# A two-layer transformer block with cross attention: new instruction lists, other pieces of the early loads, 29 chunks unsplit

### What does this kernel compute?

```python
# layer 0: hidden x (16,128,512), encoder ctx (16,128,512), 16 heads of 32
x = x + attention(LN(x) @ w_qkv + b_qkv, mask0) @ w_ao + b_ao            # g = 0
x = x + attention(q=LN(x) @ w_q, kv=ctx @ w_kv, mask1) @ w_co + b_co      # g = 1
x = x + gelu(LN(x) @ w1 + b1) @ w2 + b2                                   # m = 0
x = x + attention(q=LN(x) @ q_w, k=ctx @ k_w, v=ctx @ v_w, keys of mask_BxS2) @ cproj_w + cproj_b   # g = 2
x = x + gelu(LN(x) @ fc_w + fc_b) @ proj_w + proj_b                      # m = 1
def attention(q, k, v, mask):
    scores = jnp.einsum('bhqd,bhkd->bhqk', q, k) / jnp.sqrt(jnp.float32(HD))
    scores = scores * mask - 10000.0 * (1.0 - mask)
    probs = jax.nn.softmax(scores, axis=-1)
    return jnp.einsum('bhqk,bhkd->bhqd', probs, v)
```

### What does the change do?

The encoder is loaded in four pieces of 128 KB, each with a semaphore of its own, where it came in two of 256 KB. The three mask loads (one of them a broadcast of 256 bytes) become one load of 128 rows that lie ready side by side, and the bias rows lie in memory already repeated for 128 partitions (256 KB each), where one row was broadcast on the way. All four engines have new lists; the first batch is ahead of the second at the start, and one placeholder product of those before the first matrix product (D.100) now stands last. The list of whole chunks has 29 names instead of 28; all of K.1 is in it. The early loads have a new order.

```diff
 PE_ORDER = """
-Z.0.1.1 Z.0.1.0 D.100 Z.0.0.0 Z.0.0.1 D.102 D.103 q.0.0.1 q.0.0.3 q.0.0.2 q.0.0.0 K.0.1 K.0.0 K.0.3 K.0.2 V.0.0.1
...
+D.103 Z.0.0.1 Z.0.0.0 D.102 Z.0.1.1 Z.0.1.0 q.0.0.1 q.0.0.3 q.0.0.0 q.0.0.2 K.0.0 K.0.1 K.0.3 K.0.2 q.0.1.0 S.0.0
+q.0.1.3 V.0.0.2 V.0.0.0 q.0.1.2 q.0.1.1 V.0.1.2 V.0.0.3 T.0.0.0 S.0.1 V.0.1.3 V.0.0.1 T.0.0.3 V.0.1.1 T.0.0.2 V.0.1.0
+A.0.0.0 K.1.2 K.1.3 T.0.0.1 K.1.1 T.0.1.3 A.0.0.1 A.0.0.2 A.0.0.3 T.0.1.0 O.0.0.0 T.0.1.1 O.0.0.2 T.0.1.2 A.0.1.0
+A.0.1.3 A.0.1.1 O.0.0.1 O.0.0.3 A.0.1.2 K.1.0 O.0.1.0 O.0.1.1 Z.1.0.1 Z.1.0.0 O.0.1.3 O.0.1.2 q.1.0.2 q.1.0.3 q.1.0.1
...
+F.1.1.8 F.1.1.14 F.1.0.12 F.1.0.10 F.1.1.12 F.1.1.10 F.1.1.4 F.1.0.4 F.1.0.14 D.100
 """
...
 DVE_ORDER = """
-ST.0.1 ST.0.0 ZN.0.1 ZN.0.0 cw EZ.0.1.0 EZ.0.0.1 SH.0.1 SH.0.0 SL.0.1 SL.0.0 sK.0.1 sK.0.0 sK.0.3 sV.0.1 ms Eq.0.0.0
-sV.0.2 B.0.0.3 B.0.0.0 B.0.0.2 M.0.0.3 EH.0 M.0.0.0 sV.0.3 I.0.0.3 B.0.0.1 Eq.0.1.0 I.0.0.0 M.0.0.1 M.0.0.2 N.0.0.0
-B.0.1.3 I.0.0.1 B.0.1.1 B.0.1.2 M.0.1.1 I.0.0.2 B.0.1.0 N.0.0.2 M.0.1.3 I.0.1.1 M.0.1.0 EL.0 N.0.1.1 I.0.1.3
-CT.0.0.2 M.0.1.2 CA.0.0.0 CA.0.0.1 I.0.1.0 sO.0.3 N.0.1.3 EK.1.1 I.0.1.2 N.0.1.2 sK.1.0 EL.3 CT.0.1.0 RO.0.0 ST.1.0
-sV.1.1 EL.1 CA.0.1.1 CH.0.1.1 sV.1.2 ZN.1.0 CL.0.1.1 sV.1.0 EZ.1.0.1 sV.1.3 RO.0.1 ST.1.1 SX.1.1 Eq.1.0.0 sK.2.0
...
+ST.0.0 ST.0.1 ZN.0.0 ZN.0.1 cw EZ.0.0.0 EZ.0.1.1 EZ.0.1.0 SH.0.1 SL.0.0 SL.0.1 sK.0.0 sK.0.1 ms sK.0.3 sK.0.2 Eq.0.0.0
+EK.0.0 Eq.0.0.1 EK.0.1 sV.0.2 B.0.0.0 B.0.0.3 M.0.0.0 M.0.0.3 I.0.0.0 B.0.0.1 B.0.0.2 Eq.0.1.1 M.0.0.2 I.0.0.3 M.0.0.1
+N.0.0.3 B.0.1.3 I.0.0.2 B.0.1.0 B.0.1.2 EH.3 M.0.1.0 M.0.1.3 EL.2 I.0.0.1 M.0.1.2 B.0.1.1 I.0.1.3 M.0.1.1 CV.0.1
+I.0.1.0 CT.0.0.1 EK.1.1 sO.0.1 N.0.1.0 EH.0 I.0.1.1 EH.1 N.0.1.1 I.0.1.2 CA.0.0.1 CT.0.1.0 CT.0.1.3 CH.0.0.1 EL.0
+sO.0.3 CL.0.0.1 sV.1.3 EL.1 CA.0.1.0 RO.0.0 ST.1.0 CH.0.1.1 EK.1.0 ZN.1.0 CL.0.1.1 EZ.1.0.1 EZ.1.0.0 RO.0.1 ST.1.1
...
 WHOLE = """
-H.0.10 H.1.0 H.1.11 H.1.15 H.1.4 H.1.9 K.1.1 K.1.2 K.1.3 O.0.0 O.0.1 O.1.0 O.1.1 O.2.0 O.2.1 O.2.2 Q.0.0 Q.0.1 Q.0.2
-Q.0.3 Q.1.0 Q.1.1 Q.1.2 Q.1.3 Q.2.0 Q.2.1 Q.2.2 Q.2.3
+F.0.12 H.0.1 H.0.10 H.1.2 H.1.5 H.1.9 K.1.0 K.1.1 K.1.2 K.1.3 O.0.0 O.0.2 O.1.0 O.1.1 O.1.3 O.2.1 O.2.3 Q.0.0 Q.0.1
+Q.0.2 Q.0.3 Q.1.0 Q.1.1 Q.1.2 Q.1.3 Q.2.0 Q.2.1 Q.2.2 Q.2.3
 """
...
-SP_FIRST = 'x1 x0 w0 w1 w2 w3 w4 w5 w6 w7 w8 w9 masks enc0 enc1'
-SP_LATER = {24: 'row0', 30: 'row1', 38: 'row2', 54: 'row4', 66: 'row3'}
+SP_FIRST = 'x0 x1 w0 w1 w2 w3 w4 w5 masks w6 w7 w8 w9 w10 row0 w11 enc1 w12 w13 enc2 w14 w15 w16 enc3 w17 enc0'
+SP_LATER = {23: 'row1', 52: 'row2', 71: 'row3', 107: 'row4'}
...
-                    sp.dma_start(enc[:, 2 * half:2 * half + 2, :], a["enc"][:, 2 * half:2 * half + 2, :])\
-                        .then_inc(enc_loaded[half], 16)
+                if what.startswith("enc"):
+                    c = int(what[3])
+                    sp.dma_start(enc[:, c, :], a["enc"][c]).then_inc(enc_loaded[c], 16)
...
-                    sp.dma_start(mask0[:], a["mask0"]).then_inc(masks_loaded, 16)
-                    sp.dma_start(mask1[:], a["mask1"]).then_inc(masks_loaded, 16)
-                    sp.dma_start(keys[:], a["keys"].rearrange("(o b) k -> o b k", o=1).to_broadcast([P, NB, S]))\
-                        .then_inc(masks_loaded, 16)
+                    sp.dma_start(masks[:], a["masks"]).then_inc(masks_loaded, 16)
                 if what.startswith("row"):
                     n = int(what[3:])
-                    sp.dma_start(rows[:, n, :], a["rows"][n:n + 1, :].to_broadcast([P, D]))\
-                        .then_inc(rows_loaded[n], 16)
+                    sp.dma_start(rows[:, n, :], a["rows"][n]).then_inc(rows_loaded[n], 16)
```

More of the change, by code:

```diff
@@ L44 @@
-H.1.14 F.1.1.0 h.1.1.15 H.1.6 H.1.8 H.1.5 F.1.0.0 F.1.1.9 H.1.1 H.1.13 F.1.0.2 F.1.0.4 F.1.0.14 F.1.1.2 F.1.1.4
-F.1.1.14 F.1.0.9 H.1.10 F.1.0.12 F.1.1.12 H.1.7 F.1.1.6 F.1.0.6 H.1.3 F.1.1.15 h.1.1.11 F.1.0.15 F.1.1.13 F.1.1.3
-F.1.0.13 F.1.0.7 F.1.1.1 F.1.1.8 F.1.0.10 F.1.0.3 F.1.0.1 F.1.1.10 F.1.1.7 F.1.1.11 F.1.1.5 F.1.0.8 F.1.0.11 F.1.0.5
+D.103 Z.0.0.1 Z.0.0.0 D.102 Z.0.1.1 Z.0.1.0 q.0.0.1 q.0.0.3 q.0.0.0 q.0.0.2 K.0.0 K.0.1 K.0.3 K.0.2 q.0.1.0 S.0.0
+q.0.1.3 V.0.0.2 V.0.0.0 q.0.1.2 q.0.1.1 V.0.1.2 V.0.0.3 T.0.0.0 S.0.1 V.0.1.3 V.0.0.1 T.0.0.3 V.0.1.1 T.0.0.2 V.0.1.0
@@ new lines @@
+A.0.0.0 K.1.2 K.1.3 T.0.0.1 K.1.1 T.0.1.3 A.0.0.1 A.0.0.2 A.0.0.3 T.0.1.0 O.0.0.0 T.0.1.1 O.0.0.2 T.0.1.2 A.0.1.0
+A.0.1.3 A.0.1.1 O.0.0.1 O.0.0.3 A.0.1.2 K.1.0 O.0.1.0 O.0.1.1 Z.1.0.1 Z.1.0.0 O.0.1.3 O.0.1.2 q.1.0.2 q.1.0.3 q.1.0.1
+q.1.0.0 Z.1.1.1 Z.1.1.0 S.1.0 q.1.1.0 q.1.1.1 V.1.0.3 q.1.1.3 q.1.1.2 V.1.1.3 V.1.0.0 T.1.0.0 S.1.1 V.1.0.1 V.1.0.2
+T.1.0.1 V.1.1.2 V.1.1.1 K.2.1 A.1.0.0 A.1.0.1 T.1.0.2 T.1.0.3 V.1.1.0 O.1.0.1 K.2.3 A.1.0.3 A.1.0.2 T.1.1.1 O.1.0.0
+T.1.1.0 O.1.0.3 T.1.1.3 T.1.1.2 A.1.1.1 A.1.1.0 O.1.0.2 A.1.1.3 A.1.1.2 O.1.1.0 O.1.1.1 O.1.1.3 O.1.1.2 K.2.0 Z.2.0.1
@@ new lines @@
+Z.2.0.0 K.2.2 Z.2.1.1 Z.2.1.0 h.0.0.1 h.0.0.10 h.0.1.1 h.0.1.10 H.0.13 H.0.9 H.0.15 H.0.2 H.0.7 H.0.6 H.0.14 H.0.8
+F.0.0.9 H.0.12 F.0.1.1 F.0.1.15 H.0.0 F.0.1.9 F.0.0.15 F.0.0.10 H.0.4 F.0.1.10 H.0.11 F.0.1.13 F.0.0.1 F.0.0.13 H.0.5
+H.0.3 F.0.0.2 F.0.1.6 F.0.1.2 F.0.1.7 F.0.0.8 F.0.0.14 F.0.0.7 F.0.0.6 F.0.0.0 F.0.1.8 F.0.0.4 F.0.0.12 F.0.0.11
+F.0.0.5 F.0.0.3 F.0.1.11 F.0.1.12 F.0.1.14 F.0.1.5 F.0.1.3 Z.3.0.0 Z.3.0.1 F.0.1.0 F.0.1.4 q.2.0.3 q.2.0.0 q.2.0.1
+q.2.0.2 Z.3.1.1 Z.3.1.0 S.2.0 q.2.1.3 q.2.1.0 q.2.1.2 q.2.1.1 V.2.0.0 V.2.0.2 S.2.1 V.2.0.1 T.2.0.3 V.2.1.0 V.2.0.3
@@ new lines @@
+T.2.0.0 V.2.1.1 V.2.1.3 T.2.0.1 T.2.0.2 V.2.1.2 T.2.1.0 A.2.0.1 A.2.0.3 A.2.0.0 T.2.1.1 T.2.1.3 O.2.0.1 A.2.1.1
+A.2.0.2 A.2.1.0 O.2.0.0 O.2.0.3 T.2.1.2 O.2.0.2 A.2.1.3 A.2.1.2 O.2.1.1 O.2.1.3 O.2.1.0 O.2.1.2 Z.4.0.1 Z.4.0.0
+h.1.0.2 h.1.0.9 Z.4.1.0 Z.4.1.1 h.1.0.5 h.1.1.9 h.1.1.5 H.1.15 H.1.0 H.1.13 h.1.1.2 H.1.6 H.1.11 H.1.1 F.1.1.15
+F.1.0.0 F.1.1.5 H.1.4 F.1.0.15 F.1.1.0 H.1.3 F.1.0.5 H.1.8 H.1.14 F.1.0.9 F.1.0.2 F.1.1.9 H.1.12 F.1.1.2 H.1.7
+F.1.0.13 F.1.1.13 H.1.10 F.1.0.6 F.1.0.3 F.1.1.6 F.1.0.11 F.1.0.1 F.1.1.3 F.1.0.8 F.1.1.11 F.1.1.1 F.1.1.7 F.1.0.7
@@ L47 @@
+F.1.1.8 F.1.1.14 F.1.0.12 F.1.0.10 F.1.1.12 F.1.1.10 F.1.1.4 F.1.0.4 F.1.0.14 D.100
 """
 ACT_ORDER = """
[L49 to L62, removed]
+cl cw EZ.0.0.1 SH.0.0 rK.0.0 rK.0.1 rK.0.3 rK.0.2 rV.0.2 rV.0.0 rV.0.3 rV.0.1 X.0.0.0 X.0.0.3 Eq.0.1.0 EH.2 X.0.0.2
@@ new lines @@
+X.0.0.1 CT.0.0.0 CT.0.0.3 CV.0.0 rO.0.1 CT.0.0.2 X.0.1.3 X.0.1.0 X.0.1.1 X.0.1.2 CA.0.0.0 rV.1.3 CH.0.0.0 rO.0.3
+CT.0.1.1 CT.0.1.2 CH.0.1.0 CA.0.1.1 rV.1.1 rV.1.2 rK.2.3 rK.2.1 ZN.1.1 rV.1.0 EZ.1.1.0 X.1.0.0 X.1.0.1 rK.2.0 X.1.0.2
+rH.0.13 rK.2.2 X.1.0.3 CV.1.0 rO.1.2 X.1.1.0 X.1.1.1 CT.1.0.2 X.1.1.2 rH.0.7 X.1.1.3 CH.1.0.1 CT.1.1.1 CT.1.1.3 rH.0.9
+CA.1.1.0 rH.0.15 CA.1.1.1 ZN.2.0 EZ.2.0.0 rH.0.12 rF.0.15 EZ.2.1.1 EZ.2.1.0 SH.2.1 rH.0.14 rH.0.2 rH.0.6 rH.0.0 rH.0.8
+rF.0.9 GE.0.10 rF.0.13 HH.0.10 GE.0.1 rH.0.5 rH.0.4 rF.0.1 rH.0.11 GE.0.9 GE.0.15 HH.0.15 rF.0.10 GE.0.7 HH.0.9 rH.0.3
@@ new lines @@
+rF.0.6 GE.0.13 GE.0.8 HH.0.13 rF.0.2 GE.0.2 GE.0.6 rF.0.7 rF.0.11 rF.0.4 rF.0.5 rF.0.14 HH.0.7 rF.0.8 GE.0.14 HH.0.8
+rF.0.0 GE.0.4 GE.0.0 HH.0.0 rF.0.3 HH.0.2 rV.2.0 rV.2.2 rV.2.1 GE.0.11 GE.0.12 GE.0.5 rO.2.0 GE.0.3 rO.2.2 rV.2.3
+HH.0.3 HH.0.5 EZ.3.0.1 rH.1.15 Eq.2.0.0 rH.1.0 EZ.3.1.1 X.2.0.3 X.2.0.2 X.2.0.0 X.2.0.1 X.2.1.0 X.2.1.1 X.2.1.3 rF.1.5
+CT.2.0.2 CV.2.1 CT.2.1.1 X.2.1.2 rF.1.0 CH.2.0.1 rH.1.13 CA.2.1.0 CT.2.1.2 rH.1.6 CA.2.1.1 EZ.4.0.1 EZ.4.0.0 SH.4.0
+rH.1.14 EZ.4.1.0 rH.1.8 rF.1.15 rH.1.11 rH.1.1 rH.1.3 rH.1.4 rF.1.9 GE.1.9 GE.1.5 GE.1.0 GE.1.13 GE.1.15 HH.1.0 HH.1.5
@@ L63 @@
+rF.1.2 HH.1.15 GE.1.2 rF.1.11 rH.1.7 rH.1.10 rH.1.12 rF.1.3 HH.1.2 GE.1.3 GE.1.6 rF.1.13 rF.1.7 rF.1.1 GE.1.11 rF.1.8
+rF.1.6 GE.1.1 GE.1.4 HH.1.6 rF.1.12 rF.1.14 HH.1.3 rF.1.4 GE.1.7 HH.1.1 GE.1.12 GE.1.8 HH.1.8 rF.1.10 GE.1.14 GE.1.10
+HH.1.12 HH.1.14
 """
 DVE_ORDER = """
-ST.0.1 ST.0.0 ZN.0.1 ZN.0.0 cw EZ.0.1.0 EZ.0.0.1 SH.0.1 SH.0.0 SL.0.1 SL.0.0 sK.0.1 sK.0.0 sK.0.3 sV.0.1 ms Eq.0.0.0
-sV.0.2 B.0.0.3 B.0.0.0 B.0.0.2 M.0.0.3 EH.0 M.0.0.0 sV.0.3 I.0.0.3 B.0.0.1 Eq.0.1.0 I.0.0.0 M.0.0.1 M.0.0.2 N.0.0.0
@@ L67 @@
-B.0.1.3 I.0.0.1 B.0.1.1 B.0.1.2 M.0.1.1 I.0.0.2 B.0.1.0 N.0.0.2 M.0.1.3 I.0.1.1 M.0.1.0 EL.0 N.0.1.1 I.0.1.3
-CT.0.0.2 M.0.1.2 CA.0.0.0 CA.0.0.1 I.0.1.0 sO.0.3 N.0.1.3 EK.1.1 I.0.1.2 N.0.1.2 sK.1.0 EL.3 CT.0.1.0 RO.0.0 ST.1.0
-sV.1.1 EL.1 CA.0.1.1 CH.0.1.1 sV.1.2 ZN.1.0 CL.0.1.1 sV.1.0 EZ.1.0.1 sV.1.3 RO.0.1 ST.1.1 SX.1.1 Eq.1.0.0 sK.2.0
-B.1.0.0 B.1.0.1 M.1.0.0 M.1.0.1 B.1.0.2 I.1.0.0 Eq.1.1.0 B.1.0.3 M.1.0.3 I.1.0.1 M.1.0.2 N.1.0.1 B.1.1.2 B.1.1.0
-M.1.1.2 I.1.0.2 B.1.1.1 I.1.0.3 B.1.1.3 M.1.1.1 N.1.0.3 M.1.1.0 CA.1.0.0 I.1.1.2 I.1.1.1 M.1.1.3 I.1.1.0 N.1.1.1
@@ L72 @@
[L72 to L81, removed]
@@ L82 @@
-HL.1.12 sF.1.2 HL.1.14 sF.1.12 HH.1.6 HH.1.15 sF.1.15 sF.1.6 HH.1.13 HH.1.5 HL.1.15 HL.1.13 HL.1.6 sH.1.3 HL.1.1
-sF.1.1 sF.1.5 HH.1.3 HL.1.3 HL.1.7 sF.1.7 HL.1.8 HL.1.10 sF.1.11 HH.1.11 HL.1.11 RG.1.1 RG.1.0
```

(13 more changed lines are left out.)

65 lines of the change are left out of this document (38 added, 27 removed).

### What did one profiled run look like?

The page is one execution under the profiler, slowest core; times in us unless marked ns, Lnnn a source line. Parts: engine busy times, 40 slices in busy tenths (PEclk is TensorE's granted clock), DMA queues, the critical chain, the costliest instruction groups (busy, mean ns, idle before and its releaser), DMA issues.

```text
span 222.2 us, 4808 instructions; the slowest of 8 cores (219.7 to 222.2 us)
## 1 busy us (share of the span) xinstructions
PE 210.7 (95%) x1590; PEld 178.0 (80%) x1590; DVE 164.9 (74%) x484; ACT 136.2 (61%) x404; POOL 63.1 (28%) x61
## 2 busy tenths in 40 slices
...
GB/s 157 267 317 309 229 155 184 0 164 208 102 84 185 211 28 148 236 114 225 157 237 230 218 133 147 28 3 193 143 1 109 230 231 191 158 81 0 0 0 94
DMA packets 18599, 32.83 MB, mean 148 GB/s; under 512 B 2320, under 2 KB 3088, under 8 KB 18576
## 3 DMA queue, kind: packets, MB, share of 16 engines
...
HBM read 32.00 MB, written 0.52 MB: 146 GB/s over the span
## 4 chain that ended last, share of the span: by engine, by line
PE 61%; DVE 15%; ACT 13%; issue 5%; DMA 3%; POOL 2%; DVEq 0%; SPq 0%; ACTq 0%; POOLq 0%
PE banks L481 11%; ACT probs L657 8%; PE banks L498 7%; PE banks L499 7%; PE banks L500 7%; PE banks L489 6%; PE banks L485 6%; PE banks L487 6%; PE banks L606 4%; DMA w_raw<-in_weights 3%; PE banks L573 3%; DVE w_lo L817 2%; PE banks L495 2%; PE banks L508 2%; DVE probs L869 1%
## 5 line engine op out<-in xcount | busy, mean ns | idle before, releaser
L817 DVE TENSOR_TENSOR w_lo<-w_raw,w_hi 128x512 fp32r<-128x512 f32 x67 | 50.9, 779 | 13.2 <-ACT w_hi L625 13.2
L625 ACT ACTIVATE w_hi<-w_raw 128x512 fp32r<-128x512 f32 x84 | 48.5, 626 | 16.7 <-DMA w_raw<-in_weights 16.7
L993 POOL TENSOR_TENSOR w_lo<-w_raw,w_hi 128x512 fp32r<-128x512 f32 x17 | 23.2, 1372 | 59.8 <-ACT w_hi L625 59.8
L657 ACT ACTIVATE probs<-probs,mn 128x128 f32<-128x128 f32 x96 | 37.2, 396 | 3.4 <-DVE mn L869 3.3
L481 PEld LDWEIGHTS banks<-src,w_raw 128*128 128x128 f32 x280 | 33.5, 192 | 1.9 <-issue 0.5
L481 PE MATMUL banks<-src,w_raw 128*128 128x128 f32 (+1 forms) x280 | 34.5, 279 | 0.0
L498 PE MATMUL banks<-w_hi,h_hi 128*128 128x512 f32 x64 | 25.7, 401 | 1.7 <-ACT h_raw L721 1.2
L499 PE MATMUL banks<-w_lo,h_hi 128*128 128x512 f32 x64 | 25.1, 392 | 0.0
L500 PE MATMUL banks<-w_hi,h_lo 128*128 128x512 f32 x64 | 25.0, 390 | 0.0
L1001 POOL TENSOR_TENSOR probs<-probs,rsum 128x512 f32<-128x512 f32 x10 | 11.8, 1183 | 37.5 <-DVE rsum L878 37.3
L693 ACT ACTIVATE src<-banks,cols 128x128 f32<-128x128 f32 x22 | 8.7, 456 | 21.4 <-PE banks L508 21.4
...
## 6 DMA issues: line engine op xcount, KB each, us to landing
w_raw<-in_weights SPq DMA_DIRECT2D x112, 256.0 KB, 5.6
...
```

Source lines behind the costliest of these rows:

```text
L625: nc.scalar.activation(w_hi[:, W_SLOT[chunk], :], w_raw[:, RAW_SLOT[chunk], :], ACT.Copy)\
L657: e = nc.scalar.activation(part, part, ACT.Exp, bias=mn[:, t, j:j + 1], scale=-1.0, accum_out=sums[:, t, j:j + 1])
L817: nc.vector.tensor_tensor(w_lo[:, W_SLOT[chunk], :], w_raw[:, RAW_SLOT[chunk], :], w_hi[:, W_SLOT[chunk], :].bitcast(F32), ALU.subtract).t ...
L993: nc.gpsimd.tensor_tensor(w_lo[:, W_SLOT[chunk], :], w_raw[:, RAW_SLOT[chunk], :], w_hi[:, W_SLOT[chunk], :].bitcast(F32), ALU.subtract).t ...
```

### How fast was the old version?

| | before |
|---|---|
| time, median of 3 runs | 224.1 us (223.0 to 225.64) |
| span of the profiled execution, slowest core (its own time was not kept apart) | 222.2 us |
| spans of the 8 cores | 219.7 to 222.2 us |
| TensorE busy (granted clock 1.000 on this core) | 210.7 us, 95% |
| VectorE busy | 164.9 us, 74% |
| ScalarE busy | 136.2 us, 61% |
| GpSimd busy | 63.1 us, 28% |
| read from HBM by the core | 32.0 MB, 146 GB/s over the span |

### Faster or slower?

Run time went up by 0.53%.

| | before | after |
|---|---|---|
| time, median of 20 runs | 224.02 us | 225.19 us |
| ratio after / before | | 1.0053 (95% interval 1.0027 to 1.0079) |
| profiled execution: its time; span of the slowest core | see above; 222.2 us | 224.45 us; 222.7 us |
| spans of the 8 cores; their mean | 219.7 to 222.2; 220.9 us | 219.7 to 222.7; 221.4 us |

The change made the kernel slower by half a per cent, 1.2 us, where 1.5 us less were forecast.

The account below looks back on a forecast made before the run. TensorE was taken to bound the kernel, busy 210.7 of 222.2 us. The terms -0.4 (earlier start), +0.4 (unsplit chunk) and -1.5 us (idle time) summed to -1.5 us, 222.6 us, range 218.5 to 227 us.

Parts of the forecast that it names:

- The start and the work of TensorE: First product starts 0.43 us earlier with D.100 last; one more unsplit weight chunk costs about +0.4 us; these cancel.
- The first attention block: Softmax of block 0, 24 to 60 us: VectorE's load stays about level, and part of TensorE's 3.0 us idle returns.
- The later blocks: After block 0: they share in the 1 to 2 us of TensorE idle time expected back, here and in block 0.
- The way to the other side: Block 0: added VectorE work precedes softmax or GpSimd scalings are late; idle grows 3 us, 227 us; over 1% slower: 0.22.
- Masks, encoder and bias rows: Loads into SBUF: masks in one load and full bias rows move about the same bytes and are off the path.

### Why was the prediction wrong?

The forecast was 222.6 us, 1.5 us less, with the largest chance, 0.40, on a gain of over 1%. The time rose by 1.2 us to 225.2 us, ratio 1.0053 (1.0027 to 1.0079). It lies inside the range of 218.5 to 227 us, but the kernel moved the other way. The step that failed is the idle time of TensorE in the parts after the first attention block, which was to shrink and grew: in place of 1.5 us less idle time in all, the gaps of TensorE summed to 12.9 us instead of 11.9.

**The start and the work of TensorE: the steps right, the sizes off.** The step was that one placeholder product fewer at the start saves 0.43 us, one weight chunk more in one float32 product instead of three split ones costs about 0.4 us, and the two cancel. On the mean of the eight cores the first product starts 0.9 us earlier (10.0 and 9.1 us): 0.43 us is the placeholder, the rest is an earlier start of the unbroken row of placeholders before it. That start differs by 1 us and more from core to core in either kernel, so this rest may be chance. From there on the work by undisturbed pitches is 194.8 and 195.1 us. So the two leave a gain of 0.6 us in these executions and do not cancel; by the placeholder and the chunk alone it is 0.1 us. The price of the whole chunk was taken from query chunks, which go batch by batch; the chunk that was added is a key chunk over both batches and costs 8 records of 0.2165 us against 12 of 0.1195, 0.3 us.

**The first attention block: right.** The forecast was that VectorE's load stays level and TensorE gets idle time back. From 24 to 60 us VectorE was busy 33.8 us instead of 34.5, the gaps of TensorE in this block fell from 4.1 to 2.8 us, and the norm statistics of batch 1 that open the second attention block started 1.9 us earlier (mean of 8 cores, 55.0 and 53.1 us).

**The later blocks: wrong, and this decided.** "I expect 1 to 2 us of the idle time back, here and in the later blocks" had rows for the first attention block and none for what followed. In the first MLP the gaps of TensorE grew from 1.6 to 3.8 us, in the second from 1.7 to 2.8 us; in the second attention block by 0.25 us, and in the third they fell by 1.2 us. Together that is 2.3 us more after the first block, against 1.3 us won in it, 0.9 us won at the start and 0.3 us of added work; the mean span of the cores grew by 0.5 us.

**The main cause** is the order of two queues near the end of the first MLP. The new lists put the rounding and the subtraction of weights of the next attention block (output chunk 0, value chunk 3) ahead of the last hidden blocks. ScalarE waited 3.65 us there for a load, VectorE 3.64 us for ScalarE, and a hidden block that could have been split from about 128 us on was split at 130.4 us; TensorE, which came to it at 129.9 us, stood still until 131.2 us. With those weight steps moved behind the hidden blocks, and the last hidden blocks put in TensorE's own order, the kernel took 224.5 us beside 226.9 us for the changed kernel on the same chip: 0.9948 (0.9908 to 0.9988) of the kernel before instead of 1.0054 (1.0019 to 1.0089). So with this one misplacement repaired the change is a gain of half a per cent, near the 0.7% that was forecast. The two gaps closed in the traces of all kernels with this order. But in two of them, which carried further edits, the ratio was 1.0013 and 1.0076, so the gain of the repair alone rests on this one comparison and on two executions on another chip, at 223.9 and 224.2 us. The trace agrees with the Trainium skill, "PSUM — Partial Sum Buffer", section "Engine vs sequencer instructions", which calls the queues of ScalarE, VectorE and GpSimd strict FIFO: the ready hidden block began at 130.36 us, 0.6 us after the start of the weight split ahead of it, for which VectorE had idled 3.64 us.

**The way to the other side was named at the wrong place.** The prediction looked for it in added VectorE work in the first attention block, at 227 us. That did not happen. The other gap that is new, 1.59 us in front of the second MLP, comes from the list too: both evictions of the last norm's first batch now stand on ScalarE (1.51 us in one row), and TensorE has no other product between the transposes and the one that reads them, where it had two projection steps. Sharing them with VectorE brought that gap to 1.11 us and opened one of 0.84 us behind it. It need not be a net loss: the block before it has 1.2 us fewer gaps, and the two parts together have 3.7 us before and 3.6 us after. That the two projection steps, which filled the later gap and now stand in the earlier block, make this trade was not tested alone.

**Masks, encoder and bias rows: right that they are off the path.** With the new forms of the loads alone, on the lists of before, the ratio was 1.000 (0.9961 to 1.0038). Where a load stands in the queue seems to matter: with bias row 2 fetched 14 chunks earlier, on top of the repaired order, the ratio was 1.0076 (1.0025 to 1.0127), on another chip than the 0.9948 without it.

What stays open: the gap of 0.87 us before the first step of the second product of the first MLP. Neither an earlier split of the hidden block that it reads (0.95 us) nor an earlier bias row (1.6 us) closed it.
